# Two mixture-of-experts layers behind graph layers on one core: experts taken in order of their token counts, with a fixed width for each rank

### What does this kernel compute?

```python
# layer 0: 8 experts, top 2, hidden width 1024, gate and up projections
logits = x @ router_w + router_b
top_w, sel = jax.lax.top_k(logits, 2)
top_w = jax.nn.softmax(top_w, axis=-1)
tok_w = zeros((T, 8)).at[arange(T)[:, None], sel].add(top_w)
for each expert e:
    gate, up = split(x @ Wgu[e] + bgu[e])
    acc += ((up + 1) * quick_gelu(gate) @ Wd[e] + bd[e]) * tok_w[:, e]
# layer 1: 8 experts, top 2 of the softmax, hidden width 1024, one projection
h = gelu(x @ W1[e] + b1[e])
y += comb[:, e] * (h @ W2[e] + b2[e])
```

### Which lines change?

Each layer gets a plan: a list of passes (rank, first slot, width) known when the kernel is built. Rank 0 is expert 0, which is always first; the others are ranked on the core by their token counts, the largest as rank 1. A rank's passes have that rank's width: in layer 0 eight passes of 144, 152, 80, 144, 104, 136, 120 and 160 columns, in layer 1 nine of 64, 248, 64, 248, 64, 248, 64, 96 and 160, of which the seventh is the second part of rank 1. Tokens over a rank's room still get further passes of 160, up to 8 (6 before). All planned passes are written out, without a loop.

VectorE finds the order after the routing (`places`). SP waits for it before it loads the second pass and reads the expert's number into a register for each pass. POOL copies, for each rank, the expert's column of slots, shares, biases and its room to the rank's place (`follow_order`). VectorE waits for its rank's four copies before it makes the slots, ScalarE before the pass; the list of further passes, now in the second pass, waits for all 28. The slots of the second pass are made after its first two steps rather than before.

In layer 1 there are 6 raw buffers of 4 KB a partition and a ring of 12 split chunks; `splits` fixes how many chunks each step splits, at most two in a pass wider than 160; two more chunks are split at the end of the Chebyshev stage. Passes of at most 128 columns have one output tile and one indirect DMA.

In the attention the scores of a tile are made between the value matmuls of the next; in the last round of the scatter the edge bias matmuls come first and set a semaphore of their own, on which the logits wait; ScalarE takes the exponentials before the adjacency; the 20 matmuls on zeros become 6.

```diff
-    MORE = 2 * N // (S + 1)
-    PASSES = NE + MORE
+    MORE = 8
+    PLAN = (((0, 0, 144), (2, 0, 152), (7, 0, 80), (3, 0, 144), (6, 0, 104), (4, 0, 136), (5, 0, 120), (1, 0, 160)),
+            ((0, 0, 64), (1, 0, 248), (6, 0, 64), (2, 0, 248), (7, 0, 64), (3, 0, 248), (1, 248, 64), (5, 0, 96),
+             (4, 0, 160)))
+    PASSES = max(len(plan) for plan in PLAN) + MORE
...
+                self.raws, self.ring = (4, 8) if f == 0 else (6, 12)
...
+                lead = [AHEAD] * self.base if f == 0 else [3, 8, 3, 8, 3, 8, 5, 5, AHEAD]
+                self.ready_first = AHEAD if f == 0 else 6
+                self.splits = []
+                done = self.ready_first
+                for p in range(self.base):
+                    wide = self.plan[p][2] > S
+                    for j in range(J):
+                        upto = J * (p + 1) + lead[p]
+                        left = upto - done
+                        n = -(-left // (J - j))
+                        if f == 1 and wide:
+                            n = min(2, left)
+                        n = min(n, J * p + j + self.ring - 3 - done)
+                        n = max(n, J * p + j + 2 - done, 0)
+                        self.splits.append(range(done, done + n))
+                        done += n
...
             def load_chunk(x, e, w, c):
-                if not (isinstance(e, int) and e == 0 and c < 4):
-                    sp.wait_ge(x.whi, e * J + (c - 3))
-                    sp.wait_ge(x.wlo, e * J + (c - 3))
+                g = e * J + c
+                if g >= x.raws:
+                    sp.wait_ge(x.whi, g - x.raws + 1)
+                    sp.wait_ge(x.wlo, g - x.raws + 1)
...
+            def load_pass(x, e):
+                w = sp.value_load(order[x.f][0:1, x.plan[e][0] - 1:x.plan[e][0]], min_val=0, max_val=NE - 1)
+                for c in range(J):
+                    load_chunk(x, e, w, c)
...
-            for c in range(J):
-                load_chunk(ex[0], 1, 1, c)
-            for m, e0, e1 in ((4, 2, 4), (3, 4, 6), (1, 6, NE)):
-                load_matrix(m)
-                with sp.Fori(e0, e1) as e:
-                    for c in range(J):
-                        load_chunk(ex[0], e, e, c)
+            sp.wait_ge(order_ready, 1)
+            for e in range(1, ex[0].base):
+                if e in (2, 4, 6):
+                    load_matrix({2: 4, 4: 3, 6: 1}[e])
+                load_pass(ex[0], e)
...
+            def follow_order(f):
+                x = ex[f]
+                pool.wait_ge(order_ready, f + 1)
+                seen = [0]
+                for q, _, _ in x.plan:
+                    if q in seen:
+                        continue
+                    seen.append(q)
+                    w = pool.value_load(order[f][0:1, q - 1:q], min_val=0, max_val=NE - 1)
+                    nc.gpsimd.tensor_copy(place_q[:, :, q:q + 1], placep[:, :, bass.ds(w, 1)]).then_inc(ranked, 1)
+                    nc.gpsimd.tensor_copy(share_q[:, :, :, q:q + 1], share[:, :, :, bass.ds(w, 1)]).then_inc(ranked, 1)
+                    c = x.bias_column(q)
+                    nc.gpsimd.tensor_copy(bias_q[f][:, c:c + 1, :], bias[f][:, bass.ds(w, 1), :]).then_inc(ranked, 1)
+                    nc.gpsimd.tensor_copy(room[:, bass.ds(w, 1)], rooms[:, f, q:q + 1]).then_inc(ranked, 1)
...
-                pool.indirect_dma_start(x_dram[f], bass.IndirectOffsetOnAxis(ap=rows_i[:, e, 0:1], axis=0),
-                                        y_sb[:, 0, :], None, compute_op=ALU.add).then_inc(x.y_sent, 16)
-                pool.indirect_dma_start(x_dram[f], bass.IndirectOffsetOnAxis(ap=rows_i[0:TAIL, e, 1:2], axis=0),
-                                        y_sb[0:TAIL, 1, :], None, compute_op=ALU.add).then_inc(x.y_sent, 16)
-                pool.wait_ge(x.y_sent, 32 * (e + 1))
+                for s, n in x.tiles(e):
+                    pool.indirect_dma_start(x_dram[f], bass.IndirectOffsetOnAxis(ap=rows_i[0:n, e, s:s + 1], axis=0),
+                                            x.y_sb[0:n, s, :], None, compute_op=ALU.add).then_inc(x.y_sent, 16)
+                pool.wait_ge(x.y_sent, x.sent(e))
...
+                if j == 0 and x.planned(e) and not first:
+                    act.wait_ge(ranked, x.ranked_by(e))
...
+            for g in range(AHEAD, ex[1].ready_first):
+                weight_hi(ex[1], g)
...
+                totals = pb[2][:, 3 * T * NE:(3 * T + 1) * NE]
+                ch.add(V.tensor_copy(count[:, :], totals))
+                ch.link(V.scalar_tensor_tensor(key[:, :], totals, float(NE), tie[:, :], ALU.mult, ALU.add))
+                ch.link(V.max(first8[:, :], key[:, :]))
+                V.max_index(order[f][:, :], first8[:, :], key[:, :]).then_inc(order_ready, 1)
 
             def find_more(f):
-                counts = pb[2][:, 3 * T * NE:(3 * T + 1) * NE]
+                dve.wait_ge(ranked, 4 * (NE - 1) * (f + 1))
...
-                to_slots(x, 1)
-                to_aux(x, 1)
-                find_more(f)
-                for j in range(J):
-                    if f == 0 and j < 2:
-                        laplacian(2 * j)
-                        laplacian(2 * j + 1)
-                    expert_step(x, 0, j, 0, True)
-                    if 2 <= j < 6:
-                        (list_codes, list_experts, list_places, list_shares)[j - 2](f)
+                for e in range(x.base):
+                    for j in range(J):
+                        if f == 0 and e == 0 and j < 2:
+                            laplacian(2 * j)
+                            laplacian(2 * j + 1)
+                        expert_step(x, e, j, e % 2, e == 0)
+                        if e == 0 and j == 1:
+                            to_slots(x, 1)
+                            to_aux(x, 1)
+                        if e == 1 and j < 5:
+                            (find_more, list_codes, list_experts, list_places, list_shares)[j](f)
+                        if e == x.base - 1 and j == 0:
+                            list_biases(f)
...
+                    if t > 0:
+                        if t == 1 and k == 0:
+                            pe.wait_ge(qk_ready, 2 * K)
+                        scores(t - 1, 2 * k)
+                        scores(t - 1, 2 * k + 1)
...
+                    if r == rounds - 1:
+                        for q in range(2 * r, 2 * r + 2):
+                            pe.wait_ge(hot_ready, q + 1)
+                            for c in range(GC):
+                                for t in range(T):
+                                    edge_bias(t, src_hot_n[q % NB][:, c, t * P:(t + 1) * P], ebd_n[q % NB][:, c, :, :])
+                        edge_bias_done()
...
-            keep_busy(4, 20)
+            keep_busy(4, 6)
```

More of the change, by code:

```diff
@@ new lines, in __init__, with planned, width, first_slot @@
+                assert done == self.chunks + AHEAD, (f, done)
+            def planned(self, e):
+                return isinstance(e, int) and e < self.base
+            def width(self, e):
+                return self.plan[e][2] if self.planned(e) else S
+            def first_slot(self, e):
+                return self.plan[e][1] if self.planned(e) else 0
+            def tiles(self, e):
+                n = self.width(e)
+                return ((0, n),) if n <= P else ((0, P), (1, n - P))
@@ new lines, in sent, with tails, extra, bias_column @@
+            def sent(self, e):
+                return 16 * sum(len(self.tiles(p)) for p in range(e + 1))
+            def tails(self, e):
+                return sum(len(self.tiles(p)) - 1 for p in range(e + 1))
+            def extra(self, e):
+                return e + (NE - self.base)
+            def bias_column(self, q):
+                last = self.plan[-1][0]
+                return {last: NE - 1, NE - 1: last}.get(q, q)
+            def ranked_by(self, e):
+                qs = [q for q, _, _ in self.plan]
+                return 4 * ((NE - 1) * self.f + len(set(qs[1:qs.index(qs[e]) + 1])))
@@ new lines, in hid_bank, with stage, hi, lo @@
+            def hid_bank(self, part, b, e):
+                return pb[b][:, OFF * part:OFF * part + self.width(e)]
+            def stage(self, g):
+                n = self.raws if isinstance(g, int) else 4
+                i = g % n if isinstance(g, int) else g[0] % 4
+                return view(r_stage, 24 // self.raws * i, self.chunk, F32)
+            def hi(self, g):
+                return view(r_split, 48 // self.ring * self.slot(g), self.chunk, F16)
+            def lo(self, g):
+                step = 48 // self.ring
+                return view(r_split, step * self.slot(g) + step // 2, self.chunk, F16)
@@ L415, in hid_w, with slot, of @@
+            def slot(self, g):
+                return (g if isinstance(g, int) else self.chunks - J + g[0] % J) % self.ring
+            def of(self, e, c):
+                return e * J + c if isinstance(e, int) and e * J + c < self.chunks else (c,)
             def hid_w(self, ap, part, k):
@@ L565, in _ @@
```

(18 more changed lines are left out.)

454 lines of the change are left out of this document (256 added, 198 removed).

### What did one profiled run look like?

The page is one execution under the profiler, slowest core; times in us unless marked ns, Lnnn a source line. Parts: engine busy times, 40 slices in busy tenths (PEclk is TensorE's granted clock), DMA queues, the critical chain, the costliest instruction groups (busy, mean ns, idle before and its releaser), DMA issues.

```text
span 735.8 us, 22757 instructions
## 1 busy us (share of the span) xinstructions
PE 688.9 (94%) x8351; PEld 563.8 (77%) x8351; DVE 584.4 (79%) x1329; ACT 385.8 (52%) x690; POOL 116.3 (16%) x161
## 2 busy tenths in 40 slices
PE   5999999997789999999887999999789999999995
PEld 3658999844789999999883544444489999999993
DVE  5799999577998889888976753546798888888885
ACT  3532000133577778777754521220468888888882
POOL 2000000010000223303321000000011333333432
PEclk9999999999999999999999899999999999999998
DMA  8700111102378899898838410000258989999874
GB/s 291 274 2 3 46 46 45 46 2 75 129 243 326 286 318 284 299 332 287 272 100 285 153 49 1 0 1 1 76 177 256 253 275 266 273 277 288 262 242 133
DMA packets 38574, 128.30 MB, mean 174 GB/s; under 512 B 5536, under 2 KB 6128, under 8 KB 38368
## 3 DMA queue, kind: packets, MB, share of 16 engines
q1 hardware_dynamic: 32880, 120.44, 48.0%
q0 software_dynamic: 3264, 5.57, 4.9%
q10 hardware_dynamic: 2352, 1.23, 0.8%
HBM read 117.85 MB, written 9.37 MB: 173 GB/s over the span
## 4 chain that ended last, share of the span: by engine, by line
PE 69%; DVE 12%; DMA 7%; issue 6%; ACT 3%; POOL 2%; SPq 1%; DVEq 1%; ACTq 0%; POOLq 0%
PE pb L1618 12%; PE pb L1620 12%; PE pb L1619 12%; PE pb L1736 8%; PE pb L1862 5%; DMA r_stage<-in_chunks 4%; PE pb L1893 4%; PE pb L1895 4%; PE pb L1894 3%; DVE r_split L984 3%; PE pb L1734 2%; PE pb L1735 2%; ACT r_split L706 2%; DMA x_sb<-x_dram 2%; DMA r_split<-in_Wq 1%
## 5 line engine op out<-in xcount | busy, mean ns | idle before, releaser
L984 DVE SCALAR_TENSOR_TENSOR r_split<-r_stage,r_split 128x1024 f16<-128x1024 f32 (+1 forms) x160 | 230.6, 1443 | 44.0 <-ACT r_split L706 41.8
L706 ACT ACTIVATE r_split<-r_stage 128x1024 f16<-128x1024 f32 (+1 forms) x160 | 197.4, 1237 | 47.3 <-PE pb L1895 26.6
L1618 PE MATMUL pb<-r_work,r_split 128*128 128x160 f16 x864 | 183.0, 233 | 8.5 <-DVE r_work L1454 6.4
L1619 PE MATMUL pb<-r_work,r_split 128*128 128x160 f16 x864 | 183.0, 233 | 0.0
L1620 PE MATMUL pb<-r_work,r_split 128*128 128x160 f16 x864 | 183.0, 233 | 0.0
L1893 PE MATMUL pb<-r_work,r_split 128*128 128x160 f16 x608 | 131.0, 234 | 5.5 <-DVE r_work L1442 2.8
L1894 PE MATMUL pb<-r_work,r_split 128*128 128x160 f16 x608 | 131.0, 234 | 0.0
L1895 PE MATMUL pb<-r_work,r_split 128*128 128x160 f16 x608 | 131.0, 234 | 0.0
L1618 PEld LDWEIGHTS pb<-r_work,r_split 128*128 128x128 f16 x864 | 84.5, 98 | 10.8 <-issue 6.1
L1736 PE MATMUL pb<-r_work 128*128 128x256 f16 x512 | 86.3, 274 | 0.0
L1734 PE MATMUL pb<-r_work 128*128 128x64 f16 x512 | 86.2, 193 | 0.0
(11 more groups left out here) (300 smaller groups left out, 1254.9 us busy)
## 6 DMA issues: line engine op xcount, KB each, us to landing
r_stage<-in_chunks SPq DMA_DIRECT2D x68, 768.0 KB, 4.9
r_stage<-in_chunks SPq DMA_DIRECT2D x92, 512.0 KB
r_gnn<-in_cheb_lin SPq DMA_DIRECT2D x3, 1024.0 KB, 9.2
r_split<-in_cheb_lin SPq DMA_DIRECT2D x3, 1024.0 KB, 13.6
x_dram<-x_sb SPq DMA_DIRECT2D x10, 256.0 KB, 2.6
x_sb<-x_dram SPq DMA_DIRECT2D x8, 256.0 KB, 3.6
x_sb<-in_x SPq DMA_DIRECT2D x4, 256.0 KB, 3.8
r_split<-in_Wq SPq DMA_DIRECT2D x1, 1024.0 KB, 10.2
```

The costliest lines, as they stand in the source:

```text
L706: nc.scalar.activation(x.hi(c), x.stage(c), ACT.Copy, scale=W_SCALE).then_inc(x.whi, 1)
L984: V.scalar_tensor_tensor(x.lo(c), x.stage(c), W_SCALE, x.hi(c), ALU.mult, ALU.subtract)\
L1618: MM(o, sh, mh, start=start, stop=False)
L1619: MM(o, sh, ml, start=False, stop=False)
```

### What were the times without the change?

| | |
|---|---|
| median of 3 runs | 739.09 us (736.11 to 740.41) |
| the profiled execution | 737.56 us, of which its span 735.8 us; 1.76 us lie around the span |
| mean granted TensorE clock | 0.983 of full speed |
| busy | PE 688.9 us (94%), DVE 584.4 (79%), ACT 385.8 (52%), POOL 116.3 (16%) |
| moved by DMA | 128.30 MB, mean 174 GB/s |

### What was predicted before the run?

TensorE was taken to bound each pass, with VectorE and DMA only 3 us behind in layer 0. Gains of 3 (attention), 15, 37.5 and 3.5 sum to 59: 737.56 becomes 678.6, as a median 680 us (659 to 702).

### Did it help?

The kernel now needs 4.4% less time.

The changed kernel took 707.84 us (median of four runs, 700.90 to 711.75) against 737.60 of the kernel before on the same chip: a ratio of 0.956, with a 95% interval of 0.948 to 0.965. The ratio leaves out the run of 711.75 us, which counts as slow. The forecast was 680 (659 to 702). The profiled execution took 706.59 us, with a span of 704.8 and a mean granted clock of 0.946 (before: 735.8 and 0.983).

The account below looks back on a forecast made before the run.

Parts of the forecast that it names:

- The tails: What follows each layer's last gather: one indirect send instead of two, about 2 and 1.5 us, 3.5 gained together.
- the loop's end: Loop ends and their register arithmetic go, on sequencers beside running engines: 0, from 0 to 3 us gained.
- Rival 3: TensorE's clock falls as it waits for splits in narrow passes, so the change loses: 790 us; chance 0.04.
- Layer 0: Narrower passes in layer 0, eight as before: 15 us gained, ends 6 and 22.
- VectorE's term: VectorE's time per layer 0 pass: 20.77 us before, 19.5 to 20.5 after, since no width alters the splits.
- which four raw buffers only partly even out: Layer 0's three passes that also load 1 MB of the next stage: 22.2 us of loads, against 20.4 otherwise.
- Layer 1: Eleven passes of 160 columns become nine with 1256 columns: 187 to 149.5 us, 37.5 gained, ends 27 and 53.
- The 27: Layer 1's second pass, wide and carrying the list work: 27 us, 3.5 of them VectorE waiting for POOL's copies.
- The price of a column: TensorE's matmul takes N/2.4 + 2.7 ns at N columns, with no floor down to 64 columns.
- rival 4: Each matmul has a floor at the 69.4 ns of 160 columns, so narrowing gains nothing: 719 us; chance 0.02.
- rival 5: Widths met to the token miss by one, bringing a further pass of 17 to 21 us: about 700; chance 0.05.
- rival 1: Splits and loads hold the passes: layer 0 gives 6 us, layer 1 27, rest 5: 700 us; chance 0.16.

Follow-up runs that it names:

- the repeat: The changed kernel run again unaltered, four more runs: 706.73 us (699.28 to 711.95); its trace is of the 699.28 us execution.
- the second combination: Changed kernel with layer 1's list in its third pass, matrices loaded behind layer 0's last chunk, matmuls on zeros in tails, wide-pass splits later: 684.04 us.

### Why was the prediction wrong?

**The tails: this step failed, by 17 us of the 28 (in the profiled execution; by 9 in the repeat).** It counted a send saved (-3.5) and put the loop's end at "0, from 0 to 3 gained". It looked at the branches that go and not at the one that stays. Before, TensorE stopped behind it for 2.23 us in layer 0 (the clock was 0.80 and 0.78 there); in layer 1 it ran three further passes there, and stopped for 0.58. With those passes planned, layer 1 now jumps too: stops of 3.1 and 3.3 us, a second one of 1.56, and half clock behind them. Without the code the tails took 29.2 and 28.2 us instead of 38.5 and 37.1. No row was read for it, so neither end of the range held it. Rival 3 had the right mechanism but asked for it in the narrow passes alone, and not where all engines run dry. In the passes it came in part: below 0.9, its sign of being wrong, in two stretches of layer 1.

**Layer 0: 9.4 instead of 15.** The first pass gave 1.4 of its 3. VectorE's term held: 19.97 of 20.77 us where nothing else is in the way (forecast 19.5 to 20.5 and 21). What failed is the price of "which four raw buffers only partly even out", too low: the two passes with a matrix and no list took 22.4 and 22.9 instead of 20.5 to 21, and moving the loads gave it back. The last stretch took 27.1 instead of 24.5; its list of biases was sized right (3.87 us, forecast 4.0), but it stopped TensorE for 3.5 us and the clock fell to 0.57. In the repeat run the same stretch kept 1.00 and took 25.8.

**Layer 1: 32.5 instead of 37.5.** A wide and a narrow pass together were to take 35.0 us; the two pairs from 571.76 to 643.30 took 36.3 and 35.3. The pair with the list was to take 38.5 and took 41.5 (530.22 to 571.76). The 27 had 3.5 us for a wait for POOL that never came: POOL was done at 535.0 us, and the list began at 543.4. What came is VectorE's own queue, list and two splits a step ahead of the scaling that TensorE waits for. The half clock at the start of layer 1 (523.2 to 533.4 us) may have cost some 2 us more: the stretch behind it took 15.1 to 16.7 us at 0.84 to 0.91 in fourteen traces, and 13.7 in the one that kept 1.00 there (the second combination); no run was made for it.

**What was right.** The price of a column: TensorE's starts lie 29.2 ns apart at 64 columns and 106 at 248 (mean of some 400 distances each between 572 and 640 us), as forecast (29.4 and 106), so rival 4 is out. The number of passes, so rival 5 is out. POOL's 28 copies took 12.7 and 9.7 us (9 to 18 forecast) and delayed nobody. Attention gave 1.6 of 3, inside its ends (0.4 to 2.9 over the traces of the kernels with 6 matmuls on zeros). Layer 0's gain came nearer to rival 1 (6) than to the forecast, and by its cause; layer 1's lies halfway to rival 1 (27), and not by its cause: the later splits gave back 7.3 us with the loads as they were. Two slips in the working weigh little: 9.1 + 5 for the pass of 96 columns is 14.1, not 13.5, and in rival 3 twice 131 is 262, not 255.

### What carries over to other kernels?

Code that is skipped is not free: look where the jump over it falls, and count a stop of some 3 us and what the clock does after it. Putting the jump where every engine has a backlog would be the next thing to try; no run here did. When matmuls shrink, look at the in-order queue of the next engine: what the fast engine waits for goes ahead of work that can wait, and extra work goes into the steps with slack. Check a forecast of the steady passes against their ends as well; here the passes were within a fifth, and the ends had the wrong sign.

### What did the runs show of the hardware?

**Half clock can outlast its cause.** After the stop at 372 us TensorE was busy for 3.13, 4.00 and 4.00 of 4 us from 380 to 392, still at 0.50. Its eight first back matmuls of layer 1 took 3.68 us against 1.99 before.

**A copy on POOL can be held by VectorE's split.** POOL's timeline in layer 0, then VectorE's:

```profile
187.75 0.20 POOL L768 COPY bias_q<-bias 128x20 f32 x1
187.89 1.78 POOL L769 COPY room<-rooms 128x1 f32 x1
189.61 0.19 POOL L765 COPY place_q<-placep 128x4 f32 x1
```

```profile
187.88 1.74 DVE L1151 SCALAR_TENSOR_TENSOR r_split<-r_stage,r_split 128x1536 f16<-128x1536 f32 x1
```

The copy of one column, 0.18 us elsewhere, ends with the split, and so do, within 0.2 us, the seven other copies that took over 0.5 us. The split lost nothing (1.74 us as before). The Trainium skill (Advanced Engine Details and Errata, VectorE Performance Modes) says that VectorE's second memory port is shared with GpSimd, and that GpSimd's instructions and VectorE's two-port ones block each other. The rows fit; whether the split uses both ports, no run here shows.

**Left open.** Why some executions have a second stop behind the jump, why the clock stays at half for so different a time behind stops of the same length, and why the kernel before, out of its loop of further passes in layer 1, needed no packet there.
